# First attention of a two-layer block: a batch's second unit of maxima issued before the next batch's stack loads

## The diff under test

In the loop over the batches SyncE's issue of the second unit's maxima comes ahead of the first two loads of the next batch's stacks (side 0 of queries and keys, two transfers of 384 KB each), instead of behind them. Nothing else is changed.

```diff
                 store_maxima(0)
                 for b in range(NB):
                     more, ahead = b + 1 < NB, b + 2 < NB
+                    store_maxima(NU * b + 1)
                     if more:
                         load_stack(b + 1, 0, 0)
                         load_stack(b + 1, 0, 1)
-                    store_maxima(NU * b + 1)
                     if more:
                         load_stack(b + 1, 1, 0)
                     if b + 3 < NB:
```

## The program it belongs to

```python
h = _layernorm(x) * (1 + ca) + sa
q = h @ W_q; k = h @ W_k; v = h @ W_v
latent_kv = (k + v) @ W_down_kv
k_rec, v_rec = heads(latent_kv @ W_up_k), heads(latent_kv @ W_up_v)
scores = einsum('bhqd,bhkd->bhqk', heads(q), k_rec) / sqrt(d)
scores = scores * exp(-0.01 * abs(t[:, None] - t[None, :]))
out = einsum('bhqk,bhkd->bhqd', softmax(scores), v_rec)
x = x + ga * (out @ W_o)
```

## Baseline

| | |
|---|---|
| time, median of 3 runs | 2768.58 us (2756.93 to 2772.78) |
| profiled execution, its time | 2759.51 us |
| profiled execution, its span | 2757.7 us |
| TensorE matmul busy | 2030.6 us (74%) |
| VectorE busy | 1535.1 us (56%) |
| ScalarE busy | 1153.3 us (42%) |
| GpSimd busy | 1070.0 us (39%) |
| DMA, mean over the span | 105 GB/s |

### One profiled run, no edit

How to read it: one execution, slowest core, us unless ns; L and a number is a source line. 1 busy time by engine, 2 the same in 40 slices (tenths; PEclk the granted TensorE clock), 3 DMA queues, 4 the chain that set the end, 5 groups by cost and what they waited for, 6 DMA issues and landing times. The chain is left out here.

```text
span 2757.7 us, 56181 instructions
## 1 busy us (share of the span) xinstructions
PE 2030.6 (74%) x20248; PEld 1259.3 (46%) x20248; DVE 1535.1 (56%) x5071; ACT 1153.3 (42%) x2318; POOL 1070.0 (39%) x1020
## 2 busy tenths in 40 slices
PE   1699989899999999942120999917987889489940
PEld 0233333333333333312120899915776768379930
DVE  5577777777777777725441121135766666444432
ACT  0166656666666666630000444414544445123310
POOL 0544444444444444314565111133455554401026
PEclk6599999999999999975555999957867678589975
DMA  2433333333333333111111777422111111165525
GB/s 49 154 104 103 108 101 106 103 112 112 105 107 106 107 108 102 42 54 59 61 50 40 264 231 233 166 61 61 45 50 49 50 50 36 49 245 200 194 66 146
DMA packets 235533, 288.76 MB, mean 105 GB/s; under 512 B 56156, under 2 KB 203132, under 8 KB 228988
## 3 DMA queue, kind: packets, MB, share of 16 engines
q1 hardware_dynamic: 201980, 239.88, 27.9%
q0 software_dynamic: 18176, 40.93, 4.6%
q10 hardware_dynamic: 15104, 4.39, 0.6%
HBM read 188.24 MB, written 94.77 MB: 103 GB/s over the span
## 5 line engine op out<-in xcount | busy, mean ns | idle before, releaser
L723 DVE CUSTOM_DVE_ANT_0 sd<-pmax,late 128x512 f32<-128x512 f32 x1024 | 658.1, 684 | 186.3 <-PE pmax L477 186.0
L632 ACT ACTIVATE pt<-psco 128x512 f32<-128x512 f32 x1024 | 553.8, 597 | 283.1 <-PE psco L505 270.8
L834 POOL TENSOR_TENSOR sdc<-sd,cmax 128x512 f32<-128x512 f32 x256 | 266.4, 1040 | 530.0 <-DVE cmax L723 529.3
L477 PE MATMUL pmax<-stack_k,stack_q 48*128 48x512 bf16 x1024 | 305.5, 404 | 51.9 <-DVE cmax L723 22.2
L515 PE MATMUL pot<-pt,vx 128*16 128x512 f32 x2048 | 290.3, 640 | 12.8 <-ACT oTs L638 12.4
L1465 POOL DMA_DIRECT2D ys<-e_ysb x112 | 60.6, 541 | 483.5 <-DVE e_ysb L1447 453.0
L1345 PE MATMUL e_phid<-e_xT,e_wall 128*128 128x256 f32 x896 | 235.1, 384 | 4.5 <-DMA e_wall<-pack 3.4
L505 PE MATMUL psco<-ident,sdc 128*128 128x128 f32 x1024 | 230.9, 308 | 0.0
L500 PE MATMUL psco<-stack_q,stack_k 51*128 51x128 bf16 (+2 forms) x1536 | 205.9, 277 | 26.3 <-DMA stack_q<-cT 26.2
L1360 PEld LDWEIGHTS e_py<-e_wall,e_act_out 128*128 128x128 f32 x1792 | 217.4, 192 | 5.7
L1360 PE MATMUL e_py<-e_wall,e_act_out 128*128 128x128 f32 x1792 | 217.8, 275 | 0.0
(11 more groups left out here) (285 smaller groups left out, 3416.1 us busy)
## 6 DMA issues: line engine op xcount, KB each, us to landing
e_wall<-pack SPq DMA_DIRECT2D x72, 578.0 KB, 4.2
e_wall<-pack SPq DMA_DIRECT2D x40, 836.0 KB, 4.6
stack_q<-bounceq SPq DMA_DIRECT2D x64, 384.0 KB
stack_k<-bouncek SPq DMA_DIRECT2D x64, 384.0 KB
e_xt<-xs SPq DMA_DIRECT2D x112, 128.0 KB, 2.1
ys<-e_ysb POOLq DMA_DIRECT2D x112, 128.0 KB, 2.4
bounceq<-partsq SPq DMA_DIRECT2D x32, 384.0 KB, 3.2
bouncek<-partsk SPq DMA_DIRECT2D x32, 384.0 KB, 3.3
```

Source lines behind the costliest of these rows:

```text
L477: nc.tensor.matmul(out[:], stack_q[b % 2][o:o + KMAX, 0, i, c * P:(c + 1) * P], stack_k[b % 2][o:o + KMAX, 0, i, :], start=True, stop=True ...
L632: nc.scalar.activation(pt[g % 2][:, j, :], src[:], ACT.Exp).then_inc(sco_free, 1)
L723: nc.vector.tensor_tensor_reduce(out=sd[g % 2][:, place(j), :], in0=src[:], in1=late[:, o:o + S], scale=1.0, scalar=LOWEST, op0=ALU.mult, ...
L834: nc.gpsimd.tensor_tensor(sdc[:, g % NSD], sd[g % 2][:, :, c * P:(c + 1) * P], cmax[:, u % 2, c, :].unsqueeze(2).to_broadcast([P, 4, P]), ...
```

## A guess before measuring

The prediction took TensorE to set the pace in the first attention, waiting for maxima queued behind loads. Its sum was 2769 - 45 (second unit's waits and clock) + 20 (third unit's waits and clock) = 2744 us, range 2715 to 2782.

## Measured

New time over old: 1.0076, so slower.

The kernel with the change takes 2781.4 us, median of 19 runs (2763.3 to 2806.3), against 2759.2 us for the kernel before in as many runs beside it (2744.0 to 2776.0): a ratio of 1.0076, with a 95% interval of 1.0055 to 1.0098. By that ratio it is slower by some 21 us. The profiled execution of after has a span of 2795.5 us, in the upper half of its runs, and that of before one of 2757.7 us, near its median, so the two traces differ by more (37.8 us) than the medians do.

What follows compares the result with a forecast made beforehand.

Steps and rivals of the forecast that it cites:

- what bounds the stage: First attention, sixteen batches: TensorE sets the pace and waits 26.2 us in 13 places for maxima queued behind loads.
- the wait at the second unit would go: Start of a batch's second unit: maxima issued first, on a nearly idle queue, take away the 26.2 us of waits.
- what these waits were worth: Second unit's waits: 26.2 us plus some 15 to 20 us of clock, about 45 us gained.
- the waits of 0 to 2 us at the third unit: Third unit's maxima, now behind three loads: waits of 0 to 2 us, with some clock about 20 us given back.
- The way to the other side: Third unit: maxima land 25 to 29 us after first load, waits 4 or 5 us a batch, about 2800 us; slower 0.17.

## Afterwards

### Why the prediction was wrong

**The main cause.** The change moves a wait and makes it longer. TensorE's scores of a unit wait for four small transfers with that unit's maxima, which share one queue with the loads of the next batch's stacks, 768 KB each. The second unit's maxima no longer stand behind two of these loads, but the third unit's now land behind three, as the first two start some 12 us later than before. TensorE's waits for maxima were 26.2 us, all at the second unit; they became 40.6 us, all at the third. Each long wait also goes with a drop of TensorE's granted clock from 1.00 to 0.50, for 6.8 to 13.7 us, and that cost more than the waiting: in 14 batches that took 961.5 us before and 983.7 us after, 15.8 of the 22.2 us are longer matmuls, and 6.4 us longer idle time. These are one profiled execution each; by the medians the kernel went from 2759.2 to 2781.4 us.

**Right: what bounds the stage, and that the wait at the second unit would go.** The prediction read the wait for the maxima from the trace and put it down to the loads issued ahead of them. With one of the two loads ahead of the second unit's maxima and one behind, no wait for maxima was left and the kernel took 2727.0 us against 2753.7 us, so the waits were real cost.

**Mis-sized: what these waits were worth.** The prediction took 45 us for them, from the 5.3 us by which a batch with a long wait was longer than one without (71.0 and 65.7 us). With one load ahead and one behind, and no wait for maxima left, the 14 batches took 929.2 instead of 961.5 us: 32.3 us, and by the medians of the kernel 26.7 us. A batch without waits took 66.4 us on average, not 65.7. The sum also started from 2769 us, the median of three runs; over 19 runs the kernel before took 2759.2 us.

**Wrong: the waits of 0 to 2 us at the third unit, priced at 20 us in all.** This step turned the sign. It took 24 us from the first load to an empty queue from a single batch, one of the two in which the kernel before had not waited for maxima at all, and set it against the time that the scores could do without the maxima, a slack of about 23 us. Over all batches the third unit's maxima landed 21.7 to 31.3 us after the first load, median 25.2. The typical lateness was as foreseen, about 2 us, and about as large as the second unit's had been, as the third load takes 5 to 6.5 us more and the slack is 6.6 us longer. What the step left out is the spread: landings behind two loads lay within some 4 us of each other, those behind three within some 10 us, so five of the eleven waits were between 4.3 and 7.9 us and made up 29.8 of the 40.6 us. Against the 929.2 us without waits the new ones cost 54.5 us in 14 batches (983.7 less 929.2), not 20; by the ratios of the two kernels to before, 1.0076 and 0.989, it is some 51 us. The way to the other side that the prediction named, a wait of 4 to 5 us at the third unit with maxima landing 25 to 29 us after the first load and a time of about 2800 us, has the right mechanism; the average wait was 2.7 us a batch (40.6 over 15), and the time lay between the 2744 us forecast and these 2800. That 2781.4 us falls inside the stated range, 2715 to 2782, confirms nothing: it lies at the end where the kernel is slower, and the forecast was faster.

**How it was shown.** With the third load moved behind the third unit's maxima, and the first two as late as in the change, those waits vanished, 11.4 us of others came at the fourth unit, and the kernel took 2733.3 us, 0.75% less than before, so the late start of the loads is not the cause. With the fourth load moved ahead of them too, the waits were 111.8 us and the time 2888.3 us. Landing followed the number of loads ahead: 18.7, 25.2 and 30.1 us after the first load, for two, three and four.

**What stays open.** Why the same three loads take 22 us in one batch and 31 us in another was not tested; in the batch with the longest wait they moved 117 to 135 GB/s in the middle of their time, in one without a wait 139 to 164 GB/s. The DMA packets in the trace of the changed kernel narrow it down. Between the three loads and the maxima SyncE issues a load of x, the stage's input, of 512 packets. In each of the 13 batches that have it, 320 of them moved at once and 192 only later, in lots, as if 6 of the 16 DMA engines had first to finish their parts of the three loads. The first of these 192 moved 18.1 to 20.1 us after the first load in every batch; the last moved after 21.3 us in the batch whose maxima landed earliest and after 29.2 us in the batch with the longest wait. So a late landing goes with some engines that finish late, not with all of them; what holds these up stays open.

### What to carry to other kernels

When small urgent transfers share the DMA engines with large ones, write down for every urgent one what is issued ahead of it, how long that takes in the slowest batch, and how long the consumer can do without; moving one item past another only shifts the whole list, and the next urgent transfer may be worse off. Splitting the large block, one load ahead and one behind, gave 1.1% where moving all of it lost 0.8%. Price a wait on TensorE with the slower matmuls behind it, and take a duration that is compared with a slack from all batches, by its spread, not from the batch that happens to be free of waits.

### What the runs showed of the hardware

While only the stack loads run, the DMA share mostly stands at 0.36 to 0.41 of the 16 engines (0.38 at 722 to 724 us of the kernel after, at 124 GB/s). It goes up as soon as a load of x to 128 partitions is issued among them (issued at 707.1 us; a window of the kernel after):

```profile
706.00:708.00 2.00, 2.00 (x15) 0.77 (x13) 1.29 (x4) 1.61 (x3) 0.76 (x1) 1.00 0.38 115
708.00:710.00 2.00, 2.00 (x16) 0.96 (x16) 1.56 (x9) 1.32 (x4) 0.45 (x1) 1.00 0.67 168
710.00:712.00 2.00, 1.67 (x10) 0.41 (x8) 1.15 (x2) 0.99 (x2) 0.59 (x1) 1.00 0.37 99
```

So the loads leave more than half of the engines' time free, and the queue was slow without being full. The Trainium skill, page DMA: Bandwidth & Descriptors, section "Why a DMA increments its semaphore by 16 and not by 1", says that a transfer runs on the largest number of engines, up to 16, that divides the slowest dimension of both its access patterns; the loads' source has 6 there and their destination 48, which gives 6 of 16, or 0.375. The trace agrees with its 0.38, and with the 192 of 512 packets of the load of x, six sixteenths, that came behind the loads. By the same page and section of the Trainium skill the maxima (6 rows to 3 partitions) would run on 3 engines, the lowest-numbered ones and so among those 6. The trace agrees with the counts: after one step at its issue, a transfer of a load raises its semaphore in six more steps and a transfer of maxima in three; which engines these are no run here shows, nor what the loads would take on all 16.

A queue of its own did not free the small transfers: 3.9 us to land with two loads under way on another queue, 1.2 us alone, and 5.6 us on the loads' own queue, where a third load came right behind. The same page of the Trainium skill, section "Queues, rings and completion order", has each engine take turns between queues packet by packet; no run here shows that apart from the third load.

With four loads ahead the issue itself slowed. Timeline of SyncE in that run, the four transfers of a third unit's maxima, whose issue takes some 3 us in the kernels before and after:

```profile
242.11 7.46 SPq L379 DMA_DIRECT2D stack_q<-cT  x4
```
